# Second attention: features from queries and keys projected first, in two 64-row halves

## The chip, the cores and the metric

The kernel is written in Bass and runs on one core of a Trainium2 chip. The metric is device time in microseconds (us). A profiled execution comes with each kernel: TensorE is PE (its weight loads PEld), VectorE is DVE, ScalarE is ACT, GpSimd is POOL, and SP is the engine that issues most DMAs. All numbers of this part are of the kernel before the change.

## What is computed

Two transformer-like layers over one sequence of 2048 rows of 128 numbers, all in float32. Layer 0 is a causal 16-head softmax attention and a feed-forward part that picks one of nine paths for each row. Layer 1 is a linear attention in blocks of 32 rows with 8 heads of 16 channels, and a mixture of 8 experts. The change is in the layer-1 attention:

```python
qkv = x @ w_qkv.T
q, k, v = jnp.split(qkv, 3, axis=-1)
q, k, v = (to_blocks(q), to_blocks(k), to_blocks(v))
qp = jax.nn.elu(jnp.einsum('bhcsd,hdf->bhcsf', q, proj)) + 1.0
kp = jax.nn.elu(jnp.einsum('bhcsd,hdf->bhcsf', k, proj)) + 1.0
kv = jnp.einsum('bhcsf,bhcsd->bhcfd', kp, v)
num = jnp.einsum('bhcsf,bhcfd->bhcsd', qp, kv)
ksum = kp.sum(axis=3)
z = 1.0 / (jnp.einsum('bhcsf,bhcf->bhcs', qp, ksum) + 1e-08)
out = num * z[..., None]
```

Each head projects 16 channels of query and of key to 128 features. `elu(a)+1` is `max(a+1, exp(min(a,0)))`.

## The kernel before, in words

The rows are handled in four chunks (`CH`) of 512 columns (`CW`), held transposed as `hT`. Each engine has its own instruction list, written by hand; engines meet only at semaphores, and each engine works strictly in its written order. There is no scheduler.

**Start.** SP loads inputs; the 16 folded weights are made here. The product of a head's 16 weight rows and its 16 projection rows is one 128x128 matrix, so that features come straight from `hT`. PE makes four of them after the layer-0 value projection of each chunk (line 1243, out `ps`, in `pT`, where the raw weights lie), and ACT copies them out to `pfold` (line 667). Between them run layer 0's projections, the split of queries and keys into three bf16 parts on DVE (lines 873 and 879), and the stores of these parts by SP (line 382). Before the first attention score, PE waits for `fold_ready`, which DVE raises after six small operations on the gates (lines 902 to 907).

**Layer 0** takes the span up to about 580 us: attention scores, exponentials and values (lines 683, 915, 1243), then the feed-forward part.

**The feature loop** runs from 580 to about 690 us. Per chunk it takes 8 heads, numbered n = 8t + h. In each step PE does, in this order, `block_scores(n)` (16 matmuls, columns in four strips of 32; rows name them `ps<-KS 128*32`), `features(n + 2)` (two matmuls of 512 columns, for queries and keys, rows `ps<-hT,pfold`), `block_values(n - 1)` (rows `ps<-Vg,pT 32*32`) and what `between(t, h)` holds: transposes, the output projection, the next chunk's value projection, the router's products. A float32 matmul has two records in the trace. ACT turns a head's two banks into exp(min(a,0)) with two operations (lines 754 and 755, relu and exp, of 1024 elements), DVE finishes the feature (line 1069) and copies the block scores (line 1077), and does the norms, divisions and the router's choice in its own `between`. The banks of PSUM for features alternate by n, two each. A feature matmul waits until DVE has finished the feature two heads back; a score matmul waits for the DVE operation on its own head.

**After it** POOL issues the scattering DMAs (line 601) as the router's slots come from DVE (line 1159), then the experts follow, their results are scattered and gathered, and the output is stored.

Of the kernel before, what the change touches and what calls it, by code (L numbers as in the profile page):

```python
# [16 lines left out]
P = 128  # L17
# [11 lines left out]
def adaln_two_layers(  # L29
# [31 lines left out]
    with ctx:  # L61
        def sb(name, shape, dt=F32):
            return ctx.enter_context(nc.sbuf_tensor(name, shape, dt))

        def sem(name):
            return ctx.enter_context(nc.semaphore(name))
# [56 lines left out]
        wvT = sb("wvT", [P, D])  # L123
        pfold = sb("pfold", [P, 2 * H1, P])
        woutT = sb("woutT", [P, D])
# [22 lines left out]
        attn = shared[:, 2 * CW:6 * CW].rearrange("p (t d) -> p t d", t=TILES)  # L148
        taug = shared[0:DM + 1, 6 * CW:7 * CW]
        gsgn = rest[:, 0, :].rearrange("p (g d) -> p g d", g=4)  # L150
        gneg, gabs = (cT[:, b, :].rearrange("p (g d) -> p g d", g=4) for b in range(2))

        early = pT[:, :, :, :].rearrange("p a h s -> p (a h s)")
        wqkv16 = early[0:HD, 0:3 * H1 * D].rearrange("p (h d) -> p h d", h=3 * H1)
        proj_s = early[0:HD, 3 * H1 * D:4 * H1 * D].rearrange("p (h d) -> p h d", h=H1)
        woutr = early[:, 4 * H1 * D:4 * H1 * D + D]

# [96 lines left out]
        v2_mm = sem("v2_mm")  # L254
        v2_ready = sem("v2_ready")
        f_mm = sem("f_mm")
        f_exp = sem("f_exp")
# [109 lines left out]
        assert all(len(f) < 2 for f in found.values())  # L367

        def pos_bank(t):

            return 0 if t < CH - 2 else 1
# [8 lines left out]
        def _(sp):  # L380
# [20 lines left out]

            load(wqkv16[:, :, :], w_qkv_heads, fold_loaded)
            load(proj_s[:, :, :], proj, fold_loaded)
            load(wvrow[:, :], w_v, fold_loaded)
# [86 lines left out]
        def _(pool):  # L491
# [15 lines left out]
            link(pool.memset(onesf[:, :], 1.0))  # L507
            link(pool.memset(zeros[:, :], 0.0))
            pool.memset(onesb[:, :], 1.0).then_inc(consts, 1)
            pool.wait_ge(consts, 1)  # L510
# [119 lines left out]
        def _(act):  # L630
# [21 lines left out]
            for t in range(CH):  # L652
                for k in range(2):
                    act.wait_ge(qk_mm, 2 * t + k + 1)
                    if t >= 2:
                        act.wait_ge(qk_stored[t % 2], 16 * 6 * (t // 2))
                    act.activation(parts[:, 0, k, t % 2, :], ps[:, 2 + k, :], ACT.Copy).then_inc(qk_hi, 1)
                if t + 1 < CH:
                    modulate(0, t + 1, 0, 0, (t + 1) % 2)
                for k in range(2):  # L660
                    act.wait_ge(qk_rest, 2 * t + k + 1)
                    act.activation(parts[:, 1, k, t % 2, :], rest[:, k, :], ACT.Copy).then_inc(qk_mid, 1)
                act.wait_ge(v1_mm, t + 1)
                act.activation(vtok[:, CT * t:CT * t + CT, :], ps[:, 4, :].rearrange("p (t d) -> p t d", t=CT),
                               ACT.Copy).then_inc(v_ready, 1)
                act.wait_ge(fold_mm, t + 1)
                act.activation(pfold[:, 4 * t:4 * t + 4, :], ps[:, 5, :].rearrange("p (h f) -> p h f", h=4),
                               ACT.Copy).then_inc(fold_ready, 1)

# [77 lines left out]

            def exp_min(n):

                act.wait_ge(f_mm, n + 1)  # L750
                if n >= 2:
                    act.wait_ge(f_ready, n - 1)
                eq_ = expq[:, n % 2, :, :]
                link(act.activation(eq_, ps[:, 2 + 2 * (n % 2):4 + 2 * (n % 2), :], ACT.Relu, scale=-1.0))  # L754
                act.activation(eq_, eq_, ACT.Exp, scale=-1.0).then_inc(f_exp, 1)  # L755
# [17 lines left out]

            exp_min(0)
            exp_min(1)
            for t in range(CH + 2):
                for h in range(H1):
                    if H1 * t + h + 2 < H1 * CH:
                        exp_min(H1 * t + h + 2)
                    between(t, h)  # L780
# [20 lines left out]
        def _(dve):  # L801
# [96 lines left out]

            dve.wait_ge(fold_loaded, 16 * 7)
            dve.wait_ge(w_loaded, 16 * 4)  # L900
            dve.wait_ge(fold_mm, 2 * H1 // 4 + 1)
# [162 lines left out]
            def feature(n):  # L1064

                dve.wait_ge(f_exp, n + 1)
                if n >= 2:
                    dve.wait_ge(s_mm, n - 1)
                dve.scalar_tensor_tensor(feat[:, n % 2, :, :], ps[:, 2 + 2 * (n % 2):4 + 2 * (n % 2), :],  # L1069
                                         1.0, expq[:, n % 2, :, :], ALU.add, ALU.max).then_inc(f_ready, 1)  # L1070
# [170 lines left out]
        def _(pe):  # L1241
# [24 lines left out]
            for t in range(CH):  # L1266
# [27 lines left out]

            pe.wait_ge(fold_ready, CH)
            pe.transpose(ps[:, 5, 0:P], wvrow[:, :], identf[:, :])
            pe.transpose(ps[:, 5, P:2 * P], woutr, identf[:, :]).then_inc(fold_mm, 1)
            pe.wait_ge(fold_ready, 10)

# [194 lines left out]


            def features(n):
                t, h = n // H1, n % H1
                if h == 0:
# [35 lines left out]
            def between(t, h):  # L1534
# [48 lines left out]
                if h == 7 and 1 <= t <= CH:  # L1583
# [6 lines left out]
                    ins.then_inc(lg_mm, 1)  # L1590

            features(0)
            features(1)
            for t in range(CH + 2):
                for h in range(H1):
                    n = H1 * t + h
                    if n < H1 * CH:
                        block_scores(n)
                    if n + 2 < H1 * CH:
                        features(n + 2)  # L1600
# [97 lines left out]
```

## Time and profile before

| | us |
|---|---|
| median of 3 runs | 800.3 |
| lowest and highest | 798.96, 801.38 |
| the profiled execution's own time | 800.11 |
| its span | 798.4 |
| PE busy | 692.8 (87%) |
| DVE busy | 589.9 (74%) |
| ACT busy | 435.6 (55%) |
| POOL busy | 150.7 (19%) |

The chain that ended last is 66% PE and 21% DVE. The page gives an average over stages; the feature loop is about a seventh of the span and is looked at by itself. Busy PE counts a matmul with the time it takes to come out of the array, so an issue slot is read from the starts of neighbouring rows and not from busy time.

### The profile page before, as it was taken

How to read it: one execution, taken by the hardware profiler on the slowest of the kernel's cores; microseconds unless marked ns; L12 is line 12 of the kernel's file. 1: busy time of each engine (PE TensorE's matmuls, PEld its weight loads, DVE VectorE, ACT ScalarE, POOL GpSimd, SP SyncE). 2: the span in 40 equal slices, each digit the busy share in tenths (PEclk: the TensorE clock that was granted, in tenths of full speed). 3: DMA queues.
4: the chain of work that ended last, by engine and by line, in shares of the span. 5: the costliest groups of instructions: out<-in, count | busy, mean ns of one | idle time of the engine just before them, and what ended most of it. 6: DMA issues, size and time to landing. Idle time of an engine off the chain costs nothing.

```text
span 798.4 us, 15263 instructions
## 1 busy us (share of the span) xinstructions
PE 692.8 (87%) x5990; PEld 316.9 (40%) x5990; DVE 589.9 (74%) x1377; ACT 435.6 (55%) x827; POOL 150.7 (19%) x198
## 2 busy tenths in 40 slices
PE   4789989999999999999999999769788999723990
PEld 3532322333333333343333333426644555412780
DVE  6788899988888999898996765466887677640433
ACT  2502556676767766766667777433266776302430
POOL 7600010101002110010110101310212004452451
PEclk9855999999999999999999999979899999855996
DMA  5678600000620002500000000410000000003006
GB/s 135 167 140 128 157 1 0 2 1 1 94 26 2 1 1 42 78 1 1 1 1 1 1 1 1 169 70 1 1 1 3 2 4 30 18 17 75 24 27 171
DMA packets 30908, 31.86 MB, mean 40 GB/s; under 512 B 3989, under 2 KB 27165, under 8 KB 30565
## 3 DMA queue, kind: packets, MB, share of 16 engines
q1 hardware_dynamic: 28372, 27.76, 16.1%
q0 software_dynamic: 1792, 2.54, 1.1%
q8 instruction: 47, 0.77, 0.4%
q10 hardware_dynamic: 672, 0.59, 0.2%
q14 instruction: 25, 0.20, 0.1%
HBM read 20.64 MB, written 11.12 MB: 40 GB/s over the span
## 4 chain that ended last, share of the span: by engine, by line
PE 66%; DVE 21%; issue 3%; ACT 3%; DMA 2%; SPq 2%; POOL 1%; POOLq 0%; DVEq 0%; ACTq 0%
PE ps L1243 63%; DVE tmax L915 8%; SPq L382 2%; DVE KS L1069 2%; DVE stats L812 2%; POOL slot_in_dram L601 1%; DVE nrm L826 1%; DVE QS L933 1%; PE ps L1334 1%; ACT pT L683 1%; DVE mv L817 1%; DMA KS<-picked_dram 1%; ACT KS L755 1%; ACT KS L754 1%; DVE pT L1017 0%
## 5 line engine op out<-in xcount | busy, mean ns | idle before, releaser
L683 ACT ACTIVATE pT<-ps 128x512 f32<-128x512 f32 (+3 forms) x640 | 298.3, 538 | 172.6 <-PE ps L1243 170.5
L915 DVE TENSOR_REDUCE tmax<-ps 128x1 f32<-128x512 f32 (+3 forms) x640 | 349.1, 602 | 55.6 <-PE ps L1243 53.1
L1243 PE MATMUL ps<-KS,QS 96*128 96x512 bf16 (+3 forms) x640 | 228.4, 371 | 12.8 <-DVE tmax L915 8.6
L1243 PE MATMUL ps<-QS,KS 104*128 104x512 bf16 (+3 forms) x640 | 221.8, 354 | 3.4 <-ACT pT L683 1.6
L1243 PE MATMUL ps<-pT,Vg 128*32 128x512 f32 (+3 forms) x1280 | 151.3, 545 | 0.3 <-ACT pT L683 0.2
L1243 PEld LDWEIGHTS ps<-KS,QS 96*128 96x128 bf16 x640 | 63.5, 99 | 164.1 <-DVE tmax L915 132.1
L579 POOL TENSOR_SCALAR_AFFINE_SELECT pT<-pT 128x512 f32<-128x512 f32 x64 | 40.6, 635 | 408.2 <-ACT pT L683 408.2
L1243 PEld LDWEIGHTS ps<-QS,KS 104*128 104x128 bf16 x640 | 62.6, 99 | 71.8 <-ACT pT L683 31.7
L1243 PE MATMUL ps<-hT,pfold 128*128 128x512 f32 x128 | 63.1, 616 | 0.0
L1243 PE MATMUL ps<-causal,identb 128*128 128x128 bf16 x256 | 59.7, 234 | 0.0
L754 ACT ACTIVATE KS<-ps 128x1024 f32<-128x1024 f32 x32 | 32.7, 1023 | 32.7 <-PE ps L1243 32.7
L514 POOL TENSOR_TENSOR rstd<-ve,neghalf 128x4 f32<-128x4 f32 x20 | 20.5, 1023 | 137.7 <-DVE ve L821 137.7
L1243 PEld LDWEIGHTS ps<-pT,Vg 128*32 128x32 f32 x1280 | 25.5, 108 | 51.7 <-ACT pT L683 41.0
L1069 DVE SCALAR_TENSOR_TENSOR KS<-ps,KS 128x1024 f32<-128x1024 f32 x32 | 39.0, 1220 | 8.7 <-ACT KS L755 8.5
L601 POOL DMA_INDIRECT slot_in_dram<-nrm,slot_w x32 | 31.4, 983 | 32.1 <-issue 18.0
L755 ACT ACTIVATE KS<-KS 128x1024 f32<-128x1024 f32 x32 | 33.8, 1057 | 1.0
L1243 PEld LDWEIGHTS ps<-causal,identb 128*128 128x128 bf16 x256 | 26.5, 103 | 13.0 <-issue 0.7
L623 POOL DMA_INDIRECT picked_dram<-shared,to_row x24 | 22.9, 952 | 33.9 <-DVE shared L1228 30.9
L1243 PEld LDWEIGHTS ps<-hT,pfold 128*128 128x128 f32 x128 | 21.7, 188 | 17.1 <-issue 15.8
L784 ACT ACTIVATE Vg<-ps,modc 128x320 f32<-128x320 f32 x8 | 4.9, 617 | 39.3 <-PE ps L1612 39.3
L1226 DVE TENSOR_TENSOR shared<-ps,shared 128x128 f32<-128x128 f32 (+1 forms) x24 | 6.9, 288 | 23.3 <-PE ps L1243 22.5
L1243 PE MATMUL ps<-QS,pT 128*128 128x128 f32 (+1 forms) x192 | 23.9, 277 | 0.2 <-DVE shared L1228 0.2
(198 smaller groups left out, 651.2 us busy)
## 6 DMA issues: line engine op xcount, KB each, us to landing
QS<-in_L_ffn_w_dram SPq DMA_DIRECT2D x2, 2048.0 KB, 9.8
KS<-qk_parts_dram SPq DMA_DIRECT2D x9, 384.0 KB
qk_parts_dram<-shared SPq DMA_DIRECT2D x24, 128.0 KB, 2.5
picked_dram<-zeros SPq DMA_DIRECT2D x1, 2048.0 KB, 21.2
KS<-picked_dram SPq DMA_DIRECT2D x8, 256.0 KB, 4.9
QS<-qk_parts_dram SPq DMA_DIRECT2D x6, 256.0 KB
slot_in_dram<-zeros SPq DMA_DIRECT2D x1, 1320.0 KB, 16.4
QS<-qk_parts_dram SPq DMA_DIRECT2D x3, 384.0 KB
```

Of the source, the lines that this page charges most:

```text
L382: sp.dma_start(dst, src).then_inc(s, 16)
L514: pool.tensor_tensor(rstd[:, k % 2, :], ve[:, k % 2, :], neghalf[:, :], ALU.pow).then_inc(rstd_ready, 1)
L579: pool.affine_select(out=pm, in_=pm, compare_op=ALU.is_ge, fill=0.0, base=0, pattern=[[0, HG], [1, P]], channel_multiplier=-1).then_inc(di ...
L601: pool.indirect_dma_start(slot_in[:, :], bass.IndirectOffsetOnAxis(ap=slot_w[:, k, i:i + 1], axis=0), nrm[:, i, :], None, bounds_check=SLO ...
L623: pool.indirect_dma_start(picked[:, :], bass.IndirectOffsetOnAxis(ap=to_row[0:m, e, n:n + 1], axis=0), eo[0:m, e % 2, n, :], None, bounds_ ...
L683: act.activation(pT[:, u % 3, j, off:CW], ps[:, n % 3, off:CW], ACT.Exp, scale=SCALE)\
L754: link(act.activation(eq_, ps[:, 2 + 2 * (n % 2):4 + 2 * (n % 2), :], ACT.Relu, scale=-1.0))
L755: act.activation(eq_, eq_, ACT.Exp, scale=-1.0).then_inc(f_exp, 1)
L812: ins = dve.bn_stats(stats[:, i, :], rows(i))
L915: dve.tensor_reduce(tmax[:, it % 2, HG * qi + j, kc:kc + 1], ps[:, 3 + a % 3, 0:w], AX.X, ALU.max).then_inc(a_maxed, 1)
L1069: dve.scalar_tensor_tensor(feat[:, n % 2, :, :], ps[:, 2 + 2 * (n % 2):4 + 2 * (n % 2), :], 1.0, expq[:, n % 2, :, :], ALU.add, ALU.max).t ...
L1243: return pe.matmul(o, lhsT, rhs, start=start, stop=stop, skip_group_check=True)
```

## The change

The folded weights go. In the feature loop, each chunk is first projected once: two matmuls of 128x128 weights (`wqk`) by 512 columns give the raw queries and keys for all eight heads, laid so that partitions 0 to 63 hold the queries and 64 to 127 the keys of four heads (first matmul) and of the other four (second). ACT copies both banks to `qk`. A head's features are then two matmuls of 64 rows: queries from the lower half, keys from the upper, with the projection in the head's 16 rows of `pj` and zeros in the other heads' rows. The loads of the weights become 16 small ones in place of two, behind a wait for POOL's constants, among which is a new clearing of `pj`.

```diff
-        wqkv16 = early[0:HD, 0:3 * H1 * D].rearrange("p (h d) -> p h d", h=3 * H1)
-        proj_s = early[0:HD, 3 * H1 * D:4 * H1 * D].rearrange("p (h d) -> p h d", h=H1)
-        woutr = early[:, 4 * H1 * D:4 * H1 * D + D]
+        wqkr = early[:, 0:2 * D].rearrange("p (g d) -> p g d", g=2)
+        woutr = early[:, 2 * D:3 * D]
...
+        def head_rows(h, k):
+            at = HG * HD * k + HD * (h % HG)
+            return slice(at, at + HD)
+        feature_order = [('project', 0)]
+        for n in range(H1 * CH):
+            if n % H1 == H1 - 1 and n // H1 + 1 < CH:
+                feature_order.append(('project', n // H1 + 1))
+            feature_order.append(('head', n))
+        feature_at = {e: m for m, e in enumerate(feature_order)}
+        def feature_banks(e):
+            at = 2 + 2 * (feature_at[e] % 2)
+            return slice(at, at + 2)
...
-            load(wqkv16[:, :, :], w_qkv_heads, fold_loaded)
-            load(proj_s[:, :, :], proj, fold_loaded)
+            sp.wait_ge(consts, 1)
+            for h in range(HG):
+                for k in range(2):
+                    rows = head_rows(h, k)
+                    load(wqkr[rows, :, :], w_qkv_heads[:, H1 * k + h:H1 * k + h + HG + 1:HG, :], fold_loaded)
+                    load(pj[rows, :, h, :], proj[:, h:h + HG + 1:HG, :], fold_loaded)
...
+            link(pool.memset(pj[:, :, :, :], 0.0))
...
-                act.wait_ge(fold_mm, t + 1)
-                act.activation(pfold[:, 4 * t:4 * t + 4, :], ps[:, 5, :].rearrange("p (h f) -> p h f", h=4),
-                               ACT.Copy).then_inc(fold_ready, 1)
...
+            def copy_queries(t):
+                e = ('project', t)
+                act.wait_ge(f_mm, feature_at[e] + 1)
+                act.activation(qk[:, t % 2, :, :], ps[:, feature_banks(e), :], ACT.Copy).then_inc(qk_copied, 1)
...
+                        if ('project', t + 1) in feature_at and h + 2 == H1 - 1:
+                            copy_queries(t + 1)
+                        exp_feature(n + 2)
...
+            dve.tensor_copy(wqk[:, :, :], ps[:, 5, 2 * P:4 * P].rearrange("p (g d) -> p g d", g=2))\
+               .then_inc(fold_ready, 1)
...
-                if t == 0:
-                    pe.wait_ge(fold_loaded, 16 * 7)
-                else:
-                    pe.wait_ge(fold_ready, t)
-                for n in range(4 * t, 4 * t + 4):
-                    ins = mm(ps[:, 5, P * (n % 4):P * (n % 4) + P], wqkv16[:, n, :], proj_s[:, n % H1, :])
-                ins.then_inc(fold_mm, 1)
...
+            pe.wait_ge(fold_loaded, 16 * 21)
+            for g in range(2):
+                pe.transpose(ps[:, 5, P * (2 + g):P * (3 + g)], wqkr[:, g, :], identf[:, :])
...
+            def feature_banks_free(e):
+                m = feature_at[e]
+                if m >= 2:
+                    what, n = feature_order[m - 2]
+                    pe.wait_ge(qk_copied if what == 'project' else f_ready, n + 1)
+            def project(t):
+                e = ('project', t)
+                pe.wait_ge(hT2_ready[0], t + 1)
+                feature_banks_free(e)
+                for g in range(2):
+                    ins = mm(ps[:, feature_banks(e).start + g, :], wqk[:, g, :],
+                             hT[:, 0, 1 + CW * t:1 + CW * t + CW])
+                ins.then_inc(f_mm, 1)
             def features(n):
                 t, h = n // H1, n % H1
+                e = ('head', n)
                 if h == 0:
-                    pe.wait_ge(hT2_ready[0], t + 1)
-                if n >= 2:
-                    pe.wait_ge(f_ready, n - 1)
+                    pe.wait_ge(qk_copied, t + 1)
+                feature_banks_free(e)
                 for k in range(2):
-                    ins = mm(ps[:, 2 + 2 * (n % 2) + k, :], pfold[:, H1 * k + h, :],
-                             hT[:, 0, 1 + CW * t:1 + CW * t + CW])
+                    rows = slice(HG * HD * k, HG * HD * (k + 1))
+                    ins = mm(ps[:, feature_banks(e).start + k, :], pj[rows, h // HG, h % HG, :],
+                             qk[rows, t % 2, h // HG, :])
                 ins.then_inc(f_mm, 1)
```

PE's list at the start of the program, before: `pT` holds the raw weights, `wq` is layer 0's weights, and the rows go from the second chunk to the first attention score.

```order
L1243 MATMUL ps<-wq,hT 128x128 x4
L1243 MATMUL ps<-pT 128x128 x4
L1243 MATMUL ps<-hT,wq 128x512 x2
L1243 MATMUL ps<-wq,hT 128x128 x4
L1243 MATMUL ps<-pT 128x128 x4
L1243 MATMUL ps<-scol,wmod 128x1 x4
L1243 MATMUL ps<-wmod,smat 128x128 x4
L1296 MATMUL ps<-identf,wvrow 128x128
L1297 MATMUL ps<-identf,pT 128x128
L1243 MATMUL ps<-KS,QS 128x128
```

And of the changed kernel, the same place:

```order
L1277 MATMUL ps<-wq,hT 128x128 x4
L1277 MATMUL ps<-hT,wq 128x512 x2
L1294 MATMUL ps<-identf,nrm 128x128 x4
L1277 MATMUL ps<-wq,hT 128x128 x4
L1277 MATMUL ps<-hT,wq 128x512 x2
L1277 MATMUL ps<-wq,hT 128x128 x4
L1277 MATMUL ps<-scol,wmod 128x1 x4
L1277 MATMUL ps<-wmod,smat 128x128 x4
L1324 MATMUL ps<-identf,pT 128x128 x2
L1325 MATMUL ps<-identf,wvrow 128x128
L1326 MATMUL ps<-identf,pT 128x128
L1277 MATMUL ps<-KS,QS 128x128
```

The groups of four folding matmuls are gone, and two transposes came in.

PE's list in the feature loop before, from head 5's scores in the first chunk (`KS` the features, `Vg,pT` the block values, `wvT` the value projection):

```order
L1243 MATMUL ps<-wvT,hT 128x128 x4
L1243 MATMUL ps<-KS 32x32 x16
L1243 MATMUL ps<-hT,pfold 128x512 x2
L1243 MATMUL ps<-Vg,pT 32x17 x16
L1243 MATMUL ps<-KS 32x32 x16
L1243 MATMUL ps<-hT,pfold 128x512 x2
L1243 MATMUL ps<-Vg,pT 32x17 x16
```

The same place in the changed kernel:

```order
L1277 MATMUL ps<-wvT,hT 128x128 x4
L1277 MATMUL ps<-KS 32x32 x16
L1277 MATMUL ps<-hT,wqk 128x512 x2
L1277 MATMUL ps<-shared,pj 128x512 x2
L1277 MATMUL ps<-Vg,pT 32x17 x16
L1277 MATMUL ps<-KS 32x32 x16
L1277 MATMUL ps<-shared,pj 128x512 x2
```

The next chunk's projection stands between head 5's scores and head 7's features; `shared` is where `qk` lies.

## Rows read from the trace of the kernel before

**Rows 1.** Busy time by stretch: PE, PEld, DVE, ACT, POOL, granted clock, DMA.

```profile
591.00:604.00 13.00, 9.91 (x216) 5.48 (x216) 12.79 (x27) 8.55 (x10) 5.94 (x5) 1.00 0.01 3
...
618.54:645.30 26.76, 26.38 (x581) 15.08 (x582) 16.63 (x39) 19.06 (x22) 1.02 (x1) 1.00 0.01 2
645.30:672.25 26.95, 26.58 (x585) 15.25 (x586) 20.50 (x64) 19.07 (x22) 8.87 (x9) 1.00 0.07 21
```

**Rows 2.** Chain of waits in the feature loop: start, length, what.

```profile
626.52 9.18 PE ps L1243 x212
```

**Rows 3.** Timeline of PE, 609 to 616 us: start, length, operation, [idle before, releaser].

```profile
609.96 0.46 PE L1243 MATMUL ps<-KS 128*32 128x32 f32 x32 [0.42 <-DVE KS L1069]
610.35 1.98 PE L1243 MATMUL ps<-hT,pfold 128*128 128x512 f32 x4
612.26 0.44 PE L1243 MATMUL ps<-Vg,pT 32*32 32x17 f32 x32
612.63 0.46 PE L1243 MATMUL ps<-KS 128*32 128x32 f32 x32
...
615.79 0.46 PE L1243 MATMUL ps<-KS 128*32 128x32 f32 x32 [0.41 <-DVE KS L1069]
```

**Rows 4.** Timeline of DVE and ACT in the same stretch.

```profile
610.50 0.29 DVE L1077 COPY pT<-ps 128x128 f32<-128x128 f32 x1 [0.59 <-PE ps L1243]
...
612.37 1.02 ACT L754 ACTIVATE KS<-ps 128x1024 f32<-128x1024 f32 x1 [1.05 <-PE ps L1243]
...
614.51 1.22 DVE L1069 SCALAR_TENSOR_TENSOR KS<-ps,KS 128x1024 f32<-128x1024 f32 x1 [1.05 <-ACT KS L755]
```

**Rows 5.** Timeline of PE in layer 0's attention, 300 to 306 us.

```profile
300.96 1.07 PE L1243 MATMUL ps<-pT,Vg 128*32 128x512 f32 x8 [0.19 <-ACT pT L683]
```

**Rows 6.** Timeline of PE: head 0's scores in chunks 2 and 3.

```profile
639.88 0.46 PE L1243 MATMUL ps<-KS 128*32 128x32 f32 x32
...
666.83 0.46 PE L1243 MATMUL ps<-KS 128*32 128x32 f32 x32
```

**Rows 7.** Timeline of DVE, 649 to 662 us: where its other work starts and ends.

```profile
649.69 0.69 DVE L1096 TENSOR_TENSOR X<-ps,X 128x512 f32<-128x512 f32 x1 [0.92 <-PE ps L1243]
...
651.81 0.29 DVE L1077 COPY pT<-ps 128x128 f32<-128x128 f32 x1
...
658.98 0.16 DVE L1083 TENSOR_SCALAR den<-ps 128x16 f32<-128x16 f32 x1
...
661.22 0.28 DVE L1077 COPY pT<-ps 128x128 f32<-128x128 f32 x1
```

**Rows 8.** Timeline of all engines, 580 to 585 us: the first features.

```profile
580.02 3.60 PE L1243 MATMUL ps<-hT,pfold 128*128 128x512 f32 x8
...
581.94 1.02 ACT L754 ACTIVATE KS<-ps 128x1024 f32<-128x1024 f32 x1 [1.12 <-PE ps L1243]
...
584.08 1.23 DVE L1069 SCALAR_TENSOR_TENSOR KS<-ps,KS 128x1024 f32<-128x1024 f32 x1 [1.29 <-ACT KS L755]
```

**Rows 9.** Timeline of DVE: the last head's feature.

```profile
688.62 1.23 DVE L1069 SCALAR_TENSOR_TENSOR KS<-ps,KS 128x1024 f32<-128x1024 f32 x1 [0.17 <-issue]
```

**Rows 10.** Timeline of the start: SP's issues, PE's folding, DVE's copies.

```profile
6.80 0.43 SPq L382 DMA_DIRECT2D pT<-in_w_qkv_heads_dram  x1
...
22.18 1.38 DVE L873 TENSOR_TENSOR shared<-ps,shared 128x512 f32<-128x512 f32 x2 [0.32 <-ACT shared L657]
...
23.47 1.15 PE L1243 MATMUL ps<-pT 16*128 16x128 f32 x8
...
39.14 0.28 DVE L903 COPY wvT<-ps 128x128 f32<-128x128 f32 x1
```

**Rows 11.** Chain of waits, 22 to 34 us.

```profile
26.17 0.52 SPq L382
```

**Rows 12.** Busy time by stretch, where the granted clock fell.

```profile
516.00:521.00 5.00, 1.73 (x12) 1.30 (x12) 4.83 (x26) 0.78 (x1) 3.05 (x5) 0.96 1.00 427
521.00:526.00 5.00, 1.32 (x5) 0.90 (x6) 4.36 (x16) 1.39 (x2) 1.62 (x2) 0.50 0.25 101
```

More of the change, by code:

```diff
@@ L123, in adaln_two_layers @@
         wvT = sb("wvT", [P, D])
-        pfold = sb("pfold", [P, 2 * H1, P])
+        wqk = sb("wqk", [P, 2, P])
+        pj = sb("pj", [P, 2, HG, P])
         woutT = sb("woutT", [P, D])
@@ L149, in adaln_two_layers @@
         taug = shared[0:DM + 1, 6 * CW:7 * CW]
+        qk = shared[:, 4 * CW:8 * CW].rearrange("p (b g s) -> p b g s", b=2, g=2)
         gsgn = rest[:, 0, :].rearrange("p (g d) -> p g d", g=4)
@@ L255, in adaln_two_layers @@
         v2_ready = sem("v2_ready")
+        qk_copied = sem("qk_copied")
         f_mm = sem("f_mm")
@@ L745, in _, with exp_feature @@
                    .then_inc(ffn_copied, 1)
-            def exp_min(n):
-                act.wait_ge(f_mm, n + 1)
+            def copy_queries(t):
+                e = ('project', t)
+                act.wait_ge(f_mm, feature_at[e] + 1)
+                act.activation(qk[:, t % 2, :, :], ps[:, feature_banks(e), :], ACT.Copy).then_inc(qk_copied, 1)
+            def exp_feature(n):
+                e = ('head', n)
+                act.wait_ge(f_mm, feature_at[e] + 1)
                 if n >= 2:
@@ L753, in exp_min @@
                 eq_ = expq[:, n % 2, :, :]
-                link(act.activation(eq_, ps[:, 2 + 2 * (n % 2):4 + 2 * (n % 2), :], ACT.Relu, scale=-1.0))
+                link(act.activation(eq_, ps[:, feature_banks(e), :], ACT.Relu, scale=-1.0))
                 act.activation(eq_, eq_, ACT.Exp, scale=-1.0).then_inc(f_exp, 1)
@@ L772, in between @@
                     act.activation(gates[:, at, :], lg[:, at, :], ACT.Exp).then_inc(r_exped, 1)
-            exp_min(0)
-            exp_min(1)
+            copy_queries(0)
+            exp_feature(0)
+            exp_feature(1)
             for t in range(CH + 2):
                 for h in range(H1):
-                    if H1 * t + h + 2 < H1 * CH:
-                        exp_min(H1 * t + h + 2)
+                    n = H1 * t + h
+                    if n + 2 < H1 * CH:
+                        if ('project', t + 1) in feature_at and h + 2 == H1 - 1:
+                            copy_queries(t + 1)
+                        exp_feature(n + 2)
                     between(t, h)
@@ L896, in _ @@
             link(dve.scalar_tensor_tensor(gate[:, :, :], gsgn[:, :, :], -1.0, gabs[:, :, :], ALU.add, ALU.mult))
-            dve.wait_ge(fold_loaded, 16 * 7)
+            dve.wait_ge(fold_loaded, 16 * 21)
             dve.wait_ge(w_loaded, 16 * 4)
-            dve.wait_ge(fold_mm, 2 * H1 // 4 + 1)
+            dve.wait_ge(fold_mm, 1)
             dve.tensor_tensor(wog[:, :], wq[:, 3, :], gate[:, 0, :], ALU.mult).then_inc(fold_ready, 1)
             dve.tensor_copy(wvT[:, :], ps[:, 5, 0:P]).then_inc(fold_ready, 1)
+            dve.tensor_copy(wqk[:, :, :], ps[:, 5, 2 * P:4 * P].rearrange("p (g d) -> p g d", g=2))\
+               .then_inc(fold_ready, 1)
             dve.tensor_tensor(woutT[:, :], ps[:, 5, P:2 * P], gate[:, 2, :], ALU.mult).then_inc(fold_ready, 1)
@@ L1068, in feature @@
                     dve.wait_ge(s_mm, n - 1)
-                dve.scalar_tensor_tensor(feat[:, n % 2, :, :], ps[:, 2 + 2 * (n % 2):4 + 2 * (n % 2), :],
+                dve.scalar_tensor_tensor(feat[:, n % 2, :, :], ps[:, feature_banks(('head', n)), :],
                                          1.0, expq[:, n % 2, :, :], ALU.add, ALU.max).then_inc(f_ready, 1)
@@ L1293, in _ @@
             ins.then_inc(mod_mm, 1)
-            pe.wait_ge(fold_ready, CH)
+            pe.wait_ge(fold_loaded, 16 * 21)
+            for g in range(2):
+                pe.transpose(ps[:, 5, P * (2 + g):P * (3 + g)], wqkr[:, g, :], identf[:, :])
             pe.transpose(ps[:, 5, 0:P], wvrow[:, :], identf[:, :])
             pe.transpose(ps[:, 5, P:2 * P], woutr, identf[:, :]).then_inc(fold_mm, 1)
-            pe.wait_ge(fold_ready, 10)
+            pe.wait_ge(fold_ready, 7)
             def score_piece(a):
@@ L1493, in _ @@
                 ins.then_inc(ffn_mm, 1)
+            def feature_banks_free(e):
[11 more added lines that the diff above has]
+                ins.then_inc(f_mm, 1)
             def features(n):
                 t, h = n // H1, n % H1
+                e = ('head', n)
                 if h == 0:
-                    pe.wait_ge(hT2_ready[0], t + 1)
-                if n >= 2:
-                    pe.wait_ge(f_ready, n - 1)
+                    pe.wait_ge(qk_copied, t + 1)
+                feature_banks_free(e)
                 for k in range(2):
-                    ins = mm(ps[:, 2 + 2 * (n % 2) + k, :], pfold[:, H1 * k + h, :],
-                             hT[:, 0, 1 + CW * t:1 + CW * t + CW])
+                    rows = slice(HG * HD * k, HG * HD * (k + 1))
+                    ins = mm(ps[:, feature_banks(e).start + k, :], pj[rows, h // HG, h % HG, :],
+                             qk[rows, t % 2, h // HG, :])
                 ins.then_inc(f_mm, 1)
@@ L1590, in between @@
                     ins.then_inc(lg_mm, 1)
+            project(0)
             features(0)
@@ L1599, in _ @@
                     if n + 2 < H1 * CH:
+                        if ('project', t + 1) in feature_at and h + 2 == H1 - 1:
+                            project(t + 1)
                         features(n + 2)
```

## The prediction, written before the changed kernel ran

> **What bounds the kernel now.** I read the busy slices first, then the chain of waits from its end backwards, then the feature loop head by head. The chain is PE for most of the span, and the part that the change touches is the feature loop. There the reader should see three things. In the first chunk DVE has hardly a gap: 12.79 of 13.00 us busy [rows 1]. In the second and third chunk PE has none: 26.4 of 26.8 us and 26.6 of 27.0, while ACT works 19.1, and the chain stays on PE for 9.18 us and 212 records at a time [rows 1, 2]. And DVE, with 16.6 and 20.5 us of work in these two chunks, comes next. So a saving on PE counts in the second, third and part of the fourth chunk, and not in the first.
>
> PE's shortest step per head is 2.67 us: scores 0.39, features 1.91, values 0.37, from one start to the next [rows 3]. Eight of them are 21.4; the remaining 5.2 of a 26.95 us chunk, less a wait of 0.4, are transposes and small products (about 0.6 or 1.1 us each).
>
> There is a second limit, the loop through all engines. Scores of head n start, features n+2 follow 0.39 later, ACT starts 2.02 after these, DVE's feature 2.14 after ACT, and the scores of n+2 another 1.28 after that [rows 3, 4]. That is 5.83 us for two heads, exactly what stands between 609.96 and 615.79.
>
> **What two row halves cost.** The trace has no matmul on 64 rows. It has four column strips of one array at once: eight float32 records of 512 columns in 1.07 us [rows 5], where eight records over the whole array take 3.60 [rows 8]. With r for a record's stream and c for what follows the last one, 8r + c = 3.60 and 2r + c = 1.07 give r = 0.42, c = 0.23: strips of different matmuls stream beside each other, and a head's four records are 1.7 us in a row. Bounds for the new pair: 0.86 us if both halves stream beside each other as the strips do, 1.73 if one waits for the other (a stream's length does not depend on the rows in use, as the nearest rows have it: none is shorter for fewer). I take 0.86, since the strips are the nearest row; the two halves write different banks. The Trainium skill says of different tiles that they can load and multiply in parallel (TensorEngine Tiling (Array Packing), Tiling Modes); for four strips the trace agrees, 1.07 us. The same skill gives 3.07 times for four row tiles at 512 columns (TensorE: Matmul & The Clock Gate, Part 3), an efficiency of 0.77; by that the pair would be an estimated 1.12 us, and the saving a good third smaller.
>
> So the features' share of a PE step goes from 1.91 to 1.05 and the step from 2.67 to 1.81; ACT starts 1.16 after the features and not 2.02; the loop of two heads is 4.96, not 5.83.
>
> **What is added.** Per chunk two whole-array matmuls of 512 columns, 1.73 us on PE plus about 0.2 for one more change of tile shape (the gap of the same kind that stands before the values: 1.91 against 1.73), and on ACT a copy of 128x1024, priced as line 754's 1.02 [rows 4]. ACT's chunk goes from 19.1 to 20.1, still below the rest. The banks: the projection takes a pair, so head 7's features must wait for DVE's feature of head 6 instead of head 5. PE reaches them at about the same moment, see below.
>
> **The second and third chunk, head by head** (starts of scores, head 0 at zero).
> - Heads 0 to 2 run by the loop: head 2 at 5.0.
> - Head 2: PE is free at 5.0 + 1.81 = 6.8, the output projection takes 1.1, DVE's residual starts behind it at 8.1 and holds DVE for 2.12 us (649.69 to 651.81) [rows 7]. Then copy 0.21 and feature 1.28: head 4 at 11.7.
> - Head 4: 1.81 + 1.1 for the value projection: head 5 at 14.6, PE's limit.
> - Head 5: scores 0.39, projection 1.73 + 0.2, so head 7's features start at 16.9; DVE has finished head 6's feature by 16.9 too. ACT copies queries from 17.0 to 18.0, then head 7's relu and exp: DVE at 20.2, head 7's scores at 21.5.
> - Head 7: 1.81 + 1.0 for the router: next chunk at 24.3.
>
> Before, the third chunk took 666.83 − 639.88 = 26.95 us [rows 6] and the second 639.88 − 612.63 = 27.25 [rows 3, 6]. Two chunks of 24.3 save 5.6. That this is much less than 8 × 0.86 = 6.9 each is the projection (1.9) and DVE and ACT, which are next in line.
>
> **The fourth chunk** has no projection and ends for the features at the last of them, 688.62 − 666.83 = 21.8 us in [rows 6, 9]. Head 4 again at 11.7, head 5 at 14.5, DVE's head 6 feature 15.6 to 16.75, its own work in head 5 2.24 us (658.98 to 661.22) [rows 7], copy 0.21: 19.2. Saves 2.6. What follows (router, scattering by POOL, experts) hangs on DVE's chain and moves with it.
>
> **The first chunk** loses. Before: features at 580.02, ACT at 581.94, DVE at 584.08 [rows 8]. Now the projection stands there (ACT at 581.94 again), then its copy to 582.97, then features, 0.86 + 0.3: ACT at 584.2. That is +2.3, and since the chunk is DVE's, it stays +2.3. Near its end, head 5's projection delays PE by 1.9 in a stretch that the loop rules; the shorter loop gives most back: head 0 of the second chunk +0.5.
>
> **The start of the program.** Four foldings of 1.08 us on PE (23.47 to 24.55 is one) [rows 10] and four ACT copies go. But the chain there goes from DVE's split of the parts to SP's stores [rows 11], and this split had waited only 0.32 us for ACT, which waits for PE [rows 10]: −0.3. The new copy `wqk` (128x256) stands in DVE's row of six before the first score; a 128x128 copy takes a step of 0.20 [rows 10], twice the width 0.35. Together 0. SP: 16 small loads for two large ones, 0.43 us to issue and 0.04 between [rows 10]: 14 × 0.47 = 6.6 us more, so the 21 end near 6.8 + 9.9 = 16.7. The store on the chain is issued at 26.17 [rows 11], and the first chunk's six stores of about 0.6 each come ahead of it, so SP must be free by about 22. Hidden; past that point every microsecond of SP counts in full. POOL's clearing of `pj` stands in its first operations, before the first weights are even issued at 6.80; I take nothing for it. The loads' new wait for POOL is over by then for the same reason. Removed waits on `fold_ready` cost nothing now.
>
> **Sum.** +2.3 + 0.5 − 5.6 − 2.6 = −5.4. For the second half's weight load (never seen, between 0 and 0.19 us per head, I take 0.1 in the five or six heads where PE is in the path) +0.5. In all −4.9: 800.11 becomes 795.2; against the median, 0.2 higher, 795.4.
>
> **The rivals.**
> - Slower than before: the halves do not run together: the pair stays 1.73. The projection is then paid for nothing: start +2.3 + 0.9, the first chunk's end +1.9, and by the steps above with 2.67, 5.83 and 2.02 a chunk of 28.6, +3.0 for two; the fourth is as before. Sum +8.1: 808. For it: no row shows two row halves. Against: rows 5. It turns the sign once the pair takes over about 1.2 us.
> - They overlap in part, the second half's first pass beginning with the first half's second: three slots, 1.3 us. PE step 2.25, loop 5.4, chunk 26.5: two chunks −1.2, the fourth −1.5, start +2.7, first chunk's end +0.9: 801. Nothing in rows 5 looks like it, but its strips share all rows. By the Trainium skill's 0.77 (TensorE: Matmul & The Clock Gate, Part 3) the time would be an estimated 798.5.
> - The clock. In the first chunk PE's work in 13 us falls from 9.91 by three heads' 0.86 to 7.3, or 56%. At 35% busy (1.73 of 5.0) the granted clock, 2.4 GHz, fell to 1.2 (0.50) in the next stretch [rows 12]; at 76% it held 1.00 [rows 1]. 56% lies between. At half clock the pair is 1.73 again and scores take 0.4 more; in a DVE-bound chunk I price that at 3 us: 798.
> - DVE and ACT give way better than my steps say, and PE's work alone sets the chunks: 8 × 1.81 + 5.2 + 1.9 = 21.6. Two chunks save 11, the last 3: 789.5.
> - SP's 16 loads take over 0.9 each (the store rows are 0.6 and more apart) and push the stores: 805.
>
> **How the numbers follow.** Forecast 0.55, better loops 0.09, partial overlap 0.11, clock 0.08, no overlap 0.13, SP 0.04. The likeliest case alone spans 792.5 to 797.5. The range 789 to 803 leaves out the no-overlap case and the slow SP (0.17), and just takes in the best one. A change below 0.3% (2.4 us) can't be told from none: 797.9 to 802.7. Faster: forecast, better loops and a third of the clock case, 0.67; same: the rest of the clock case and the partial overlap, 0.16; slower 0.17.
>
> **What would show it.** Right: a head's four `pj` records in about 1.1 us busy, values 1.05 after the features' start; chunks of about 24.3 between head 0s; the first DVE feature 2.3 later after the first projection's start; DVE waits for PE shorter, ACT idle less; the first attention score still near 40.3 us. Wrong: four records in 2 us (no overlap), a granted clock of 0.50 between 582 and 605, SP issuing loads beyond 20 us, or a chunk of 22 or 26 us.

## The result, and the profile after

The changed kernel takes 795.11 us, median of 7 runs (794.01 to 796.53), against 799.55 (797.35 to 802.75) for the kernel before on the same chip: a ratio of 0.9949, with a 95% interval of 0.9931 to 0.9967. The forecast was 795.4. The profiled execution took 794.92 us, its span 793.2 (798.4 before).

Below are the page's first lines for the changed kernel and its group of the feature matmuls (busy us, mean ns of one record); the last line is the same group in the kernel before.

```profile
span 793.2 us, 15254 instructions
...
PE 676.5 (85%) x5976; PEld 307.4 (39%) x5976; DVE 590.4 (74%) x1378; ACT 437.3 (55%) x827; POOL 151.6 (19%) x199
...
L1277 PE MATMUL ps<-shared,pj 64*128 64x512 f32 x128 | 40.6, 717 | 1.1 <-ACT shared L773 1.1
```

```profile
L1243 PE MATMUL ps<-hT,pfold 128*128 128x512 f32 x128 | 63.1, 616 | 0.0
```

One record is on the mean longer than before (717 for 616 ns), because those of the first chunk ran at a lower clock; together they keep PE busy for less, because two of them run at a time. PE's busy time fell by 16.3 us, the span by 5.2: about two thirds of the saving shortened nothing. Where the 5.2 came from, by the start of the same operation in both traces:

| stretch | measured, us | forecast, us |
|---|---|---|
| program start to the first score of the first attention (40.28, now 40.89) | +0.6 | 0 |
| from there to the first chunk's start in the loop (580.02, now 579.08) | −1.55 | 0 |
| from there to head 0 of the second chunk (612.63, now 614.62) | +2.9 | +2.8 |
| second chunk (27.25, now 24.61) | −2.6 | −2.95 |
| third chunk (26.95, now 24.22) | −2.7 | −2.65 |
| fourth chunk to the last feature (21.79, now 19.57) | −2.2 | −2.6 |
| from there to the end | +0.4 | 0 |
| weights of the second half | not seen | +0.5 |

The loop gave −4.7, and −4.9 was forecast. The two rows ahead of it and the row of the end were forecast at nothing; they add up to −0.55.

PE, ACT and DVE in the loop, one head and the start of the next (start, length, operation, [idle before, releaser]); it answers to [rows 3, 4]:

```profile
609.44 0.46 PE L1277 MATMUL ps<-KS 128*32 128x32 f32 x32
609.83 1.13 PE L1277 MATMUL ps<-shared,pj 64*128 64x512 f32 x4
610.89 0.44 PE L1277 MATMUL ps<-Vg,pT 32*32 32x17 f32 x32
611.21 1.01 ACT L782 ACTIVATE KS<-ps 128x1024 f32<-128x1024 f32 x1
611.33 1.22 DVE L1103 SCALAR_TENSOR_TENSOR KS<-ps,KS 128x1024 f32<-128x1024 f32 x1 [1.06 <-ACT KS L783]
612.61 0.46 PE L1277 MATMUL ps<-KS 128*32 128x32 f32 x32 [1.28 <-DVE KS L1103]
```

The values start 1.06 after the features (1.91 before), and PE now waits 1.28 us for DVE where it had waited 0.42. By stretch (PE, PEld, DVE, ACT, POOL busy, then granted clock), the first chunk's middle and the second and third chunk, against [rows 1]:

```profile
588.00:605.00 17.00, 15.26 (x284) 8.18 (x283) 16.73 (x42) 10.69 (x11) 6.71 (x6) 0.52 0.01 2
614.62:639.23 24.61, 21.59 (x584) 12.76 (x584) 16.20 (x36) 20.42 (x23) 1.02 (x1) 1.00 0.01 3
639.23:663.45 24.22, 21.93 (x589) 12.93 (x589) 20.15 (x63) 19.95 (x23) 3.90 (x4) 1.00 0.03 10
```

PE now has 3.0 and 2.3 us free in these two chunks, where it had 0.8 and 0.4. The chain of waits says who took over. It had stayed on PE for 9.18 us at a time [rows 2]. In the third chunk it now goes from PE through ACT to DVE and then stays on DVE, from 642.94 to 650.79, before it returns to PE (start, length, what):

```profile
637.95 2.83 PE ps L1277 x76
...
640.80 1.03 ACT KS L782
641.85 1.06 ACT KS L783
642.94 1.22 DVE KS L1103
...
646.05 1.22 DVE KS L1103
```

### The profile page after: what moved, and what is told of

Same layout as the page of the kernel before. It is cut to its first block, busy times and chain, and to the rows that moved or that the text cites. A ratio compares the mean times of both kernels' runs of the same rounds, so it can differ in the third digit from the quotient of the medians.

```text
span 793.2 us, 15254 instructions
## 1 busy us (share of the span) xinstructions
PE 676.5 (85%) x5976; PEld 307.4 (39%) x5976; DVE 590.4 (74%) x1378; ACT 437.3 (55%) x827; POOL 151.6 (19%) x199
## 4 chain that ended last, share of the span: by engine, by line
PE 65%; DVE 22%; ACT 4%; issue 3%; DMA 2%; POOL 1%; SPq 1%; POOLq 0%; DVEq 0%; ACTq 0%
PE ps L1277 63%; DVE tmax L949 8%; DVE KS L1103 3%; DVE stats L844 2%; POOL slot_in_dram L626 1%; DVE nrm L858 1%; SPq L402 1%; ACT KS L783 1%; DVE QS L967 1%; ACT KS L782 1%; PE ps L1363 1%; ACT pT L705 1%; DVE mv L849 1%; DMA KS<-picked_dram 1%; PE ps L1661 1%
## 5 line engine op out<-in xcount | busy, mean ns | idle before, releaser
L1277 PE MATMUL ps<-shared,pj 64*128 64x512 f32 x128 | 40.6, 717 | 1.1 <-ACT shared L773 1.1
L1277 PE MATMUL ps<-KS 128*32 128x32 f32 x1024 | 16.0, 209 | 14.8 <-DVE KS L1103 14.4
## 6 DMA issues: line engine op xcount, KB each, us to landing
slot_in_dram<-zeros SPq DMA_DIRECT2D x1, 1320.0 KB, 16.7
```

What stands on the lines that cost most here:

```text
L1277: return pe.matmul(o, lhsT, rhs, start=start, stop=stop, skip_group_check=True)
```

## The experiments

Eight kernels ran, four with each of two sets of runs of the kernel before, whose medians were 798.78 and 798.64 us. Ratios are all to the kernel before of the same set; edits are to the changed kernel. Against the changed kernel, whose own ratio is 0.9949, the ratios compare more safely than the medians.

**1. The halves made whole again.** The weights get zeros in the other half's rows (which DVE clears at the start), and each matmul uses all 128 rows.

```diff
-ins = mm(ps[:, feature_banks(e).start + k, :], pj[rows, h // HG, h % HG, :], qk[rows, t % 2, h // HG, :])
+ins = mm(ps[:, feature_banks(e).start + k, :], pj[:, k, h // HG, h % HG, :], qk[:, t % 2, h // HG, :])
```

> The two feature matmuls of a head again span all 128 rows of TensorE, the first with zeros in the weights of the lower 64 rows, the second with zeros in the upper 64; nothing else of the changed kernel moves but that the second half of the weights is cleared too, by VectorE at the start. Theory of the prediction (the halves run side by side, and that is where the gain of the stage comes from): a head's feature pair goes from 1.13 us (x4) back to about 2.0, the loop of two heads from 4.9 to about 5.7, chunks 2 and 3 from 24.6 and 24.2 to about 27 to 28, three and a half such chunks give +8 to +12 us: about 805 us. Rival (the gain comes from the missing folds and shorter chains, overlap counts little): chunks grow by under 0.5 us each, about 797 us.

Measured: 808.25 us (807.55 to 810.26), ratio 1.0114 (1.0099 to 1.0129). The group of the features, the loop on PE and two chunks:

```profile
L1280 PE MATMUL ps<-shared,pj 128*128 128x512 f32 x128 | 62.9, 615 | 1.1 <-ACT shared L775 1.1
...
618.34 1.98 PE L1280 MATMUL ps<-shared,pj 128*128 128x512 f32 x4
620.25 0.44 PE L1280 MATMUL ps<-Vg,pT 32*32 32x17 f32 x32
...
617.95:646.92 28.97, 28.18 (x594) 15.81 (x584) 16.48 (x36) 20.94 (x23) 1.02 (x1) 1.00 0.01 2
646.92:675.59 28.67, 28.29 (x589) 15.97 (x588) 20.51 (x63) 20.11 (x23) 4.73 (x5) 1.00 0.04 11
```

Without halves side by side the change is 1.1% slower than the kernel before, by 1.7 us in each of these chunks (28.97 for 27.25, 28.67 for 26.95). That is the price of the projection, which PE pays almost in full (1.93 was forecast for it). The halves then take off 4.4 and 4.5. This is the prediction's first rival, run: it gave 808 us and chunks of 28.6.

**2. Both matmuls on the same half.** It separates "two different halves" from "64 rows are cheaper". The second matmul repeats the first one's features, so the output is not that of the layer.

```diff
-rows = slice(HG * HD * k, HG * HD * (k + 1))
+rows = slice(0, HG * HD)
```

> Both feature matmuls of a head take their weights and queries from rows 0 to 63, so the second one's features are those of the first one's head (the output differs for that reason); sizes, counts and order are those of the changed kernel. Theory (the pair is fast because the two matmuls lie on different 64-row halves of TensorE): a pair of features takes 1.9 to 2.0 us again in place of 1.13, chunks grow from 24.4 to about 28.8, the time is that of the run with all 128 rows, about 808 us. Rival (a matmul of 64 rows is cheaper by itself, whichever rows it lies on): pairs stay near 1.13 us and the time near 795.

Measured: 840.95 us (832.2 to 846.11), ratio 1.0554 (1.0517 to 1.0591). The mechanism is as the theory has it, the time is not. On PE, and by stretch:

```profile
625.13 1.98 PE L1277 MATMUL ps<-shared,pj 64*128 64x512 f32 x4
627.04 0.44 PE L1277 MATMUL ps<-Vg,pT 32*32 32x17 f32 x32
...
663.05 3.78 PE L1277 MATMUL ps<-shared,pj 64*128 64x512 f32 x4
...
624.74:653.88 29.14, 28.34 (x594) 15.71 (x585) 16.47 (x36) 20.93 (x23) 1.02 (x1) 1.00 0.01 2
656.57:690.83 34.26, 34.26 (x451) 18.22 (x445) 17.08 (x56) 15.94 (x18) 1.98 (x2) 0.60 0.01 2
```

At a granted clock of 1.00 the chunk is that of experiment 1 (29.14 and 28.97 us), and the pair takes 1.98. So 64 rows are no cheaper than 128; two different halves are. But over 34.26 us of the next chunk the granted clock was 0.60 on the mean, 2.4 GHz with long stretches of 1.2, and the pair took 3.78, although PE is busy in the whole stretch. Experiment 1, as busy, held 1.00 there. The median lies 33 us over the expectation of 808. The profiled run, the fastest, took 832.20; against experiment 1's trace its first, third and fourth chunk are 8.4, 11.9 and 3.2 us longer, and the second, at full clock, 0.2. So the lower clock accounts for this run's excess; the slower runs have no trace. Nobody expected it, and why the clock fell here and not in experiment 1 is not known.

**3. The first projection earlier**, in the last chunk of the stage before, behind its value projection, in banks 1 and 2.

```diff
         def feature_banks(e):
+            if e == ('project', 0):
+                return slice(1, 3)
...
                     copy_values(0)
+                    copy_queries(0)
...
-            copy_queries(0)
             exp_feature(0)
...
                     project_values(0)
+                    project(0)
...
-            project(0)
             features(0)
```

> The projection of the first chunk's queries is put behind the value projection of the last chunk of the stage before, where TensorE waits 2.08 us for VectorE and ScalarE is idle for 6.95 us, into two other banks. Theory (the first chunk of the attention loop is set by VectorE, which got its first features 2.26 us later by the projection and its copy): VectorE's first features come 2 to 2.6 us earlier against the last work of the stage before, the gain is kept through the chunks, about 792.8 us. Rival (what starts earlier waits again for something else, or the stage before is held up by the projection): less than 0.7 us, about 794.8.

Measured: 792.04 us (790.83 to 793.09), ratio 0.9913 (0.99 to 0.9925). The projection and DVE's first feature:

```profile
572.89 3.22 PE L1279 MATMUL ps<-hT,wqk 128*128 128x512 f32 x4
...
583.20 1.22 DVE L1105 SCALAR_TENSOR_TENSOR KS<-ps,KS 128x1024 f32<-128x1024 f32 x1
```

The same in the changed kernel, without the move, with the first features between them:

```profile
579.08 1.88 PE L1277 MATMUL ps<-hT,wqk 128*128 128x512 f32 x4
...
582.08 1.99 PE L1277 MATMUL ps<-shared,pj 64*128 64x512 f32 x8 [1.11 <-ACT shared L773]
...
585.40 1.23 DVE L1103 SCALAR_TENSOR_TENSOR KS<-ps,KS 128x1024 f32<-128x1024 f32 x1 [3.11 <-ACT KS L783]
```

DVE had waited 3.11 us for its first feature and waits no more. By the medians 3.1 us are kept (2.9 by the ratios), some more than the 2.3 that were expected, because DVE's wait had been longer than what the projection added to it: it had waited before the change too (1.29 us [rows 8]). So the delay at the loop's start could have been avoided.

**4. The weights' clearing by DVE** in place of POOL.

```diff
-            sp.wait_ge(consts, 1)
+            sp.wait_ge(pj_clear, 1)
...
-            link(pool.memset(pj[:, :, :, :], 0.0))
...
+            dve.memset(pj[:, :, :, :], 0.0).then_inc(pj_clear, 1)
```

> The weights' 128x1024 clearing goes from GpSimd to VectorE, which has nothing to do then. Theory (GpSimd's clearing of 0.95 us pushes its clearing of the keys' buffer, and VectorE's first work ends only when that one ends): VectorE's first row on the denominators' constant ends near 6.0 us in place of 6.95, the first attention scores come near 40.2 us in place of 40.89, and the time is 0.3 to 1 us shorter unless the clock's change of level at 80 us comes out differently. Rival (the start is set by the loads, and the 0.61 us came from the added copy of the projection's weights): the first scores stay within 0.2 us of 40.89 and the time within 0.2.

Measured: 794.8 us (792.86 to 796.8), ratio 0.9953 (0.9937 to 0.9969). First the changed kernel's start, then this kernel's, with its first score:

```profile
2.15 0.95 POOL L533 MEMSET pj<- 128x1024 f32 x1
...
3.42 3.51 POOL L543 MEMSET KS<- 128x4096 f32 x1
5.27 1.68 DVE L876 TENSOR_SCALAR cden<-cexp 128x2 f32<-128x2 f32 x1 [5.27 <-ACT cexp L665]
```

```profile
2.41 3.51 POOL L543 MEMSET KS<- 128x4096 f32 x1
5.07 0.88 DVE L877 TENSOR_SCALAR cden<-cexp 128x2 f32<-128x2 f32 x1 [3.08 <-ACT cexp L665]
...
39.84 0.29 PE L1278 MATMUL ps<-KS,QS 96*128 96x128 bf16 x1 [7.27 <-DVE browg L942]
```

The start is 1.05 us earlier (39.84 for 40.89), as the theory has it. SP's loads are issued at the same times in both (their last starts at 18.72 and 18.73), so it is not they. DVE's small first operation ends with POOL's clearing each time, at 6.95 or 5.95. In this trace 1.03 of it is still there at 498 us, and the span is 1.6 shorter. The times of the other runs do not confirm it: the median fell by 0.3, the ratios are the same (0.9953 and 0.9949), and the six runs lie up to 3.9 us apart. The mechanism is shown by the trace, a gain in time is not.

**5. Experiments 3 and 4 together.**

> The early projection and the clearing of the weights on VectorE together. Theory: the early projection's 3 us are kept, and the start's 1.04 us come on top (first exponential of the first attention at 50.5 in place of 51.3), about 791 us. Rival (the start's microsecond is taken back where TensorE's granted clock comes back to full level near 80 us, as the run with the clearing alone was only 0.3 us shorter in its median): no better than 792.

Measured: 791.39 us (789.79 to 792.16), ratio 0.9906 (0.9886 to 0.9926), the fastest kernel here; that it beats experiment 3 is not shown, the intervals overlap. In the trace it leads the kernel before by 2.2 us at 498 us, where experiment 3 was 0.6 behind; at the first score of the second attention it leads experiment 3 by only 1.2 (583.27 and 584.47). 1.6 us went on the way. DVE, still 3.65 us ahead of experiment 3 in the stage before, waits again for its first feature, and the granted clock on PE differs (DVE's row first, then the stretch):

```profile
582.00 1.22 DVE L1106 SCALAR_TENSOR_TENSOR KS<-ps,KS 128x1024 f32<-128x1024 f32 x1 [2.37 <-ACT KS L786]
...
565.00:572.00 7.00, 6.13 (x23) 4.41 (x22) 6.75 (x21) 1.55 (x3) 1.01 (x1) 0.50 0.00 0
```

In experiment 3 it was 1.00 in the same stretch of the span. PE's lead over experiment 3 fell there from 3.67 us (563.28 for 566.95) to 0.96 (574.99 for 575.95), with the same matmuls taking longer: the value projection 2.08 for 1.55, the first chunk's projection 3.59 for 3.22. So in this run the lower clock took back what the start had gained.

**6. The foldings back**, as idle work.

```diff
+                act.wait_ge(fold_mm, t + 1)
+                act.activation(early[:, 1024:1536], ps[:, 5, :], ACT.Copy).then_inc(fold_ready, 1)
...
+                if t > 0:
+                    pe.wait_ge(fold_ready, t)
+                for n in range(4):
+                    ins = mm(ps[:, 5, P * n:P * n + P], identf[0:HD, :], identf[0:HD, :])
+                ins.then_inc(fold_mm, 1)
```

> The changed kernel with four steps like the removed foldings put back at the start (four 16-row matmuls of 128x128 each and a copy of 128x512 by ScalarE, into space that nobody reads). Theory of the prediction (removing the foldings takes 0.3 us off the start, which the copy of the projection's weights gives back): the first exponential of the first attention comes 0.3 us later than the changed kernel's 51.3. Rival (the trace of the changed kernel shows its delay of 1.0 us at 7 us down to 0.3 at 33): 0.7 us later, near 52.0, and the time 0.7 us longer, about 795.8.

Measured: 796.86 us (795.6 to 799.85), ratio 0.9985 (0.997 to 1.0001).

```profile
41.98 0.29 PE L1279 MATMUL ps<-KS,QS 96*128 96x128 bf16 x1 [3.28 <-DVE browg L943]
```

The first score comes at 41.98 in place of 40.89, more than either expectation. But the 1.1 us does not arise where the foldings stand. DVE's split of the second chunk starts at 23.18, and at 23.19 without them, and the chain is level with the changed kernel's until one store of SP takes 1.71 us to issue. That store here, the same one in the changed kernel (chain of waits), and the next one in the kernel before:

```profile
29.66 1.71 SPq L402
```

```profile
29.68 0.62 SPq L402
```

```profile
29.33 1.38 SPq L382 DMA_DIRECT2D qk_parts_dram<-shared  x1
```

Both kernels with foldings have one long issue there, and no other kernel has; but experiment 1, without foldings, has one of 1.64 us at 36.19, off the chain. So whether the foldings lengthen the issue is open, and by the prediction's way, through the split, they cost nothing here. The median is 1.8 us above the changed kernel's, 2.9 by the ratios: the foldings cost something, and the one trace explains only 1.1 of it.

**7. The weights loaded twice**, the second time where nobody reads.

```diff
 load(pj[rows, :, h, :], proj[:, h:h + HG + 1:HG, :], fold_loaded)
+load(pj2[rows, :, h, :], proj[:, h:h + HG + 1:HG, :], fold_loaded)
```

> The eight loads of the weights (16 rows by 2 by 128 elements) are issued twice, the second time into space that nobody reads, and the weights' users wait for all of them. Theory of the prediction (SyncE's extra issues are hidden: its stores are waited for by nobody near): SyncE's loads end 4.7 us later, near 24 us, its stores start near 24 in place of 20.9, the time stays within 0.5 us of 795.1. Rival (the queue decides the start of the attention): the first exponential comes 1 to 4 us later than 51.3 and the time with it, 796 to 799.

Measured: 797.47 us (796.54 to 798.79), ratio 0.9979 (0.9963 to 0.9995). SP's last load and first stores, ACT waiting for those, the first score:

```profile
23.72 1.13 SPq L403 DMA_DIRECT2D gb_rows<-in_L_ffn_beta_dram  x1
...
24.89 7.71 SPq L403 DMA_DIRECT2D qk_parts_dram<-shared  x12
...
30.58 1.08 ACT L684 ACTIVATE shared<-ps 128x512 bf16<-128x512 f32 x2 [4.96 <-DMA qk_parts_dram<-shared]
...
44.32 0.29 PE L1279 MATMUL ps<-KS,QS 96*128 96x128 bf16 x1 [4.45 <-DVE browg L943]
```

The rival is right: with SP's last load ending 5.7 us later (24.85 for 19.16; 0.7 of it is one long issue, 1.13 for 0.43) the first score is 3.4 us late. The changed kernel's own loads end like this:

```profile
18.73 0.43 SPq L402 DMA_DIRECT2D gb_rows<-in_L_ffn_beta_dram  x1
20.89 10.04 SPq L402 DMA_DIRECT2D qk_parts_dram<-shared  x12
```

They end 1.7 us before the first store. Of 5.7 us more, 3.4 reached the first score, so about 2.3 were to spare (an estimate from these two traces), and not the 5 that the prediction thought.

**8. The features of the first chunk twice**, to keep PE busy.

```diff
-for k in range(2):
+for k in (0, 1, 0, 1) if t == 0 else (0, 1):
```

> In the first chunk of the attention loop each pair of feature matmuls is issued twice, which computes the same values and keeps TensorE busier. Theory (VectorE sets this chunk, so the fall of TensorE's granted clock to half between 588.3 and 605.4 us cost nothing): if the clock stays at full level the second chunk's first scores move by less than 0.3 us and the time by less than 0.3. Rival (the fall cost the 3 us that the prediction gave it): about 2 to 3 us faster if the clock stays up, about 792.5.

Measured: 797.7 us (796.71 to 800.01), ratio 0.9984 (0.9972 to 0.9995). By stretch:

```profile
588.00:605.00 17.00, 15.28 (x317) 7.39 (x303) 15.37 (x40) 9.85 (x11) 4.95 (x5) 0.90 0.01 2
```

The granted clock was 0.90 in place of 0.52, and yet head 0 of the second chunk came 2.75 us later (617.37). Both expectations missed: the doubled matmuls stand ahead of ACT and DVE and cost more than the clock gave, so this run does not price the clock in this chunk. Others do. From the first score to head 0 of the second chunk it took 27.94 us in the changed kernel, 27.68, 27.96 and 27.64 in experiments 3, 5 and 6, which all had the low clock for 17 us there, and 27.60 and 27.59 in experiments 4 and 7, which had it for 10. In experiment 4:

```profile
592.00:596.00 4.00, 1.95 (x70) 0.99 (x68) 3.90 (x9) 2.08 (x2) 0.00 (x0) 1.00 0.00 0
596.00:604.00 8.00, 7.21 (x147) 4.94 (x145) 7.42 (x14) 5.42 (x6) 6.08 (x5) 0.57 0.01 2
```

So 7 us more at 1.2 GHz cost between nothing and 0.4 us in this chunk.

## Why the prediction held, and which of its steps did not

**The pair on two halves: held.** 0.86 us of stream was taken from the column strips [rows 5]; the values start 1.06 after the features, 1.05 was forecast. Experiments 1 and 2 show that it is the two different halves that do it. The Trainium skill says that different tiles can load and multiply in parallel (TensorEngine Tiling (Array Packing), Tiling Modes); the 1.13 us for four records agree. The Trainium skill's 3.07 times for four row tiles (TensorE: Matmul & The Clock Gate, Part 3), an efficiency of 0.77, put on two, gave an estimated 1.12 us of stream. The measured start of the values leaves no room for it. (By that figure the saving would have been smaller by 0.26 of 0.86 us, under a third and not "a good third".)

**Second and third chunk: held.** These are the starts of scores in the third chunk, head 0 at zero. Forecast were 5.0, 11.7, 14.6, 21.5, 24.3 for heads 2, 4, 5, 7 and the next chunk; measured 4.99, 11.61, 14.51, 21.41, 24.22. In the second chunk head 2 came at 5.38, and the 0.3 us stay; why it was late there was not followed.

**Fourth chunk: nearly held.** It took 19.57 for 19.2. The forecast had no clock in this chunk, but the granted clock fell at 677.3, at head 6 (in the kernel before at 691.3, behind the last feature):

```profile
677.30:683.02 5.72, 5.02 (x142) 3.20 (x143) 5.03 (x20) 3.48 (x4) 0.00 (x0) 0.50 0.02 3
```

DVE waits 0.33 us there for the router's product from PE. In experiment 8, where the clock fell 2.6 us earlier in this chunk, it took 20.30. So the missing 0.4 is likely the clock's, which is argued from these rows and not isolated.

**Loop start: held, as it was counted.** From the projection's start to DVE's first feature it is 6.32 us, where 4.06 had stood from the features' start: +2.26 for +2.3; to head 0 of the second chunk +2.9 for +2.8. But DVE sets this chunk, and its wait for that feature grew only from 1.29 to 3.11, by 1.8: PE's first matmul of the loop came 0.4 us earlier against DVE's work than before.

**Weights of the second half, +0.5: wrong, nothing.** 0.01 us per head at most. Without this term the sum of the loop would have been −5.4, against −4.7: the missing 0.7 is what the second (0.3) and fourth chunk (0.4) fell short, not weights. Two errors of the sum nearly cancelled here.

**Program start, 0: wrong in its parts.** The prediction took nothing for POOL's clearing, because the loads do not wait for it. But POOL's next clearing stands behind it, and DVE's first operation ends with that one (experiment 4). So DVE's split of the second chunk starts 1.01 us later than in [rows 10], and it waits as long as before, so that the −0.3 for the foldings did not come by this way:

```profile
23.19 1.29 DVE L905 TENSOR_TENSOR shared<-ps,shared 128x512 f32<-128x512 f32 x2 [0.32 <-issue]
...
39.61 0.42 DVE L936 COPY wqk<-ps 128x256 f32<-128x256 f32 x1
```

The second row is the new copy, a step of 0.34, as forecast. The long issue in the run of the kernel before (1.38 us, shown in experiment 6) held that kernel back by 0.74 behind the split. 1.01 − 0.74 + 0.34 is the measured 0.61. So the start's parts were off by 1.0 and 0.3, and an event of one run hid most of it. And SP's loads ended at 19.2, not 16.7: a small load takes mostly 0.56 to 0.59 us to issue here, not the 0.43 of the large one [rows 10].

**Clock return, −1.5: not in the prediction.** The first attention runs at 1.2 GHz at first. In the changed kernel's profiled run full clock was back by 80 us:

```profile
80.00:84.00 4.00, 3.79 (x30) 1.28 (x28) 3.81 (x9) 2.14 (x5) 0.64 (x1) 1.00 0.82 163
```

In experiment 3, whose first score stands at the same 40.9 us, it was not:

```profile
80.00:84.00 4.00, 4.00 (x17) 1.20 (x16) 2.41 (x6) 0.88 (x2) 0.64 (x1) 0.50 0.89 191
```

Five traces begin the attention 0.6 us behind the kernel before. At 120 us three of them (changed kernel, experiments 2 and 8) lead it by 0.8 to 0.9, and two (experiments 1 and 3) trail by 0.5. So this 1.4 us belongs to the single run, not to the change. Without it the profiled run would have taken about 796.3, and the 795.2 forecast for it would have been 1.1 too low, which is the start's +0.6 and the end's +0.4. When the clock came back in the other six runs is not known, so how much of this stands in the median of 795.11 stays open. That the median fell within 0.3 us of the forecast is therefore partly luck: the loop held, and what was not forecast happened to add up to little.

**The clock rival** had its mechanism right and its price wrong. The granted clock in the first chunk did fall to 0.50 (0.52 over 588 to 605 us), and a pair took

```profile
593.02 2.08 PE L1277 MATMUL ps<-shared,pj 64*128 64x512 f32 x4
```

but DVE, busy for 16.73 of 17.00 us, set the pace. 7 of these 17 us cost at most 0.4 us (experiment 8), and the whole chunk came out 0.1 over a forecast with no clock in it. What all 17 cost was not measured, but it is nothing like 3 us.

## What to carry to other kernels

Two float32 matmuls of 512 columns that each use one 64-row half of TensorE, with different banks as targets, take little more than one. It pays only where PE ends the waits, and only until the next engine does: 16.3 us off PE brought 5 here. Work that such a change puts at the head of a stage (a projection and its copy) belongs into the idle slots of the stage before; that was worth 3 us more. An added clearing on POOL or an added load on SP has to be followed through its queue to whoever comes behind it. And when two single traces differ by a microsecond, look for a long issue or a shift of the clock in either of them before the change is given the difference.

## What the runs showed of the hardware that was not expected

- A PE that the profile calls busy throughout can still lose its clock. With the 64-row matmuls one after the other on the same half, the granted clock averaged 0.60 over a stretch with 34.26 of 34.26 us busy; before it fell, PE had been busy for 28.34 of 29.14 us in the chunk ahead. With 128 rows and 28.29 of 28.67 it was 1.00.
- A DVE operation on 128x2 elements took 0.89 us before and 1.68 after, and ended both times when POOL's clearing of 128x4096 ended (5.92 and 6.93).
- Kernels with nearly the same program up to there had the full clock back at about 80 us (79.6 to 80.1, three traces) or at 84.1 (two traces) in the first attention, worth 1.4 us. A change of 1 us at the start can vanish in that or seem doubled.
- A store that SP mostly issues in 0.60 us took 1.38 us in the kernel before, 1.64 in experiment 1 and 1.71 in experiment 6, once in each start. On the chain that cost 0.7 and 1.1 us. What lengthens it is not known.
